# Expert inputs gathered through an inverse permutation; sort keys and bucket numbers computed in another way

## The edit

- `keys(0)` sums 25 one-hot planes with a tree of adds in place of one strided reduction.
- The bucket of each of the 416 tiles is found by two matmuls (starts turned into a column, then a sum over 24 partitions) in place of operations on one partition.
- 184 edge columns are placed by TensorE (before 168), 208 scattered in batches of 8 (before 224 in batches of 7).
- The node rows are stored in order. The inverse of `place_x` is made by 50 one-hot matmuls that accumulate in one bank, and each expert tile is gathered by GpSimd into three buffers. The scatter, its zero fill and the loads by the sync queue are gone.
- Eight steps of `edge_features` move between expert rounds 1 to 8 on VectorE, and TensorE's expert loop is unrolled.

```diff
-    KS = 168
+    KS = 184
-    SC = 7
+    SS = 8
+    XR = 3
...
-            with sp.Fori(0, TE // 2) as q:
-                sp.dma_start(routed_x[ds(q * (2 * P), 2 * P), :].rearrange("(p r) d -> p (r d)", r=2),
-                             wk(10816, 2 * D)).then_inc(rx_zero, 16)
...
-            sp.wait_ge(rx_in, 16 * 2 * NT)
+            for g in range(NG):
+                sp.wait_ge(xn_ok, g + 1)
+                sp.dma_start(rows_x[g * GC:(g + 1) * GC, :].rearrange("(t p) d -> p t d", p=P),
+                             XN3[:, g * GT:(g + 1) * GT, :]).then_inc(xn_out, 16)
+            sp.wait_ge(xn_out, 16 * NG)
+            sp.wait_ge(xn_tr, NG)
             sp.dma_start(b1_b, b10.rearrange("e h -> (e h)").unsqueeze(0).to_broadcast([P, NX * H0])).then_inc(bias_in, 16)
-            for b in range(2):
-                sp.dma_start(xt[b], routed_x[b * P:(b + 1) * P, :]).then_inc(xt_in[b], 16)
...
-            pool.wait_ge(xn_ok, NG)
-            pool.wait_ge(place_ok, 1)
-            for t in range(NT):
-                for k in range(2):
-                    pool.indirect_dma_start(routed_x, bass.IndirectOffsetOnAxis(ap=place_x[:, k, t:t + 1], axis=0),
-                                            XN_all[:, t * D:(t + 1) * D], None).then_inc(rx_in, 16)
+            pool.wait_ge(xn_out, 16 * NG)
+            pool.wait_ge(inv_ok, 1)
+            for i in range(TE):
+                if i >= XR:
+                    pool.wait_ge(xt_tr, i - XR + 1)
+                pool.indirect_dma_start(xt[i % XR], None, rows_x,
+                                        bass.IndirectOffsetOnAxis(ap=idx_x[:, i:i + 1], axis=0)
+                                        ).then_inc(xt_in[i % XR], 16)
...
+            def buckets_mm(w):
+                pe.wait_ge(starts_step, 4 * w + 1)
+                pe.matmul(bank[6][0:NB - 1, 300:301], totals[0:1, 4, 1:NB], ones[0:1, 0:1], start=True, stop=True
+                          ).then_inc(starts_step, 1)
+                pe.wait_ge(starts_step, 4 * w + 3)
+                pe.matmul(bank[4][0:1, 0:T], ones[0:NB - 1, 0:1], begun, start=True, stop=True
+                          ).then_inc(starts_step, 1)
+
             totals_mm(1)
+            pe.wait_ge(masks_step, 3)
+            buckets_mm(0)
             for b in range(2):
...
             table(0, relations, lambda: totals_mm(2))
+            buckets_mm(1)
...
+            for c in range(2 * NT):
+                pe.wait_ge(inv_oh, c + 1)
+                pe.matmul(bank[7][:, 0:TE], inv_soh[c % 4], inv_toh[:, c, :], start=(c == 0),
+                          stop=(c == 2 * NT - 1)).then_inc(inv_mm, 1)
...
             expert_round(0, False)
-            with pe.Fori(1, ER - 1) as j:
+            for j in range(1, ER - 1):
                 expert_round(j, False)
...
-                step.done(dve.tensor_reduce(bucket_f, onehot_b.rearrange("p (b c) -> p c b", c=EC), AX, ALU.add))
+                if w == 0:
+                    for half in (12, 6, 3, 1):
+                        step.done(dve.tensor_tensor(onehot_b[:, 0:half * EC], onehot_b[:, 0:half * EC],
+                                                    onehot_b[:, half * EC:2 * half * EC], ALU.add))
+                        step.settle()
+                    step.done(dve.tensor_tensor(onehot_b[:, 0:EC], onehot_b[:, 0:EC],
+                                                onehot_b[:, 2 * EC:3 * EC], ALU.add))
+                    step.settle()
+                    step.done(dve.tensor_tensor(bucket_f, onehot_b[:, 0:EC], onehot_b[:, 24 * EC:25 * EC], ALU.add))
+                else:
+                    step.done(dve.tensor_reduce(bucket_f, onehot_b.rearrange("p (b c) -> p c b", c=EC), AX, ALU.add))
...
-                bucket_of_tiles(T, NB, arena[0:1, 0:T * (NB - 1)], arena[0:1, T * NB:T * NB + T],
-                                bucket_row[w][:, 0:T])
+                dve.memset(pause[:, 1:2], 0.0).then_inc(starts_step, 1)
+                dve.wait_ge(starts_step, 4 * w + 2)
+                step.done(dve.tensor_copy(start_col, bank[6][0:NB - 1, 300:301]))
+                step.settle()
+                dve.tensor_scalar(begun, iota_tile[0:NB - 1, 0:T], start_col, None, ALU.is_ge).then_inc(starts_step, 1)
+                dve.wait_ge(starts_step, 4 * w + 4)
+                step.done(dve.tensor_copy(bucket_row[w][:, 0:T], bank[4][0:1, 0:T]))
+                step.settle()
...
-            last.then_inc(place_ok, 1)
+            step.done(last)
+            step.settle()
+
+            dve.wait_ge(xn_out, 16 * NG)
+            step.done(dve.tensor_scalar(inv_i[0], place_x[:, :, :], P - 1, None, ALU.bitwise_and))
+            step.done(dve.tensor_scalar(inv_i[1], place_x[:, :, :], 7, None, ALU.logical_shift_right))
+            step.done(dve.tensor_scalar(inv_id, iota_b[:, :], float(P), node_id[:, 0:1], ALU.mult, ALU.add))
+            step.settle()
+            step.done(dve.tensor_copy(inv_slot, inv_i[0]))
+            step.done(dve.tensor_copy(inv_tile, inv_i[1]))
+            step.settle()
+            step.done(dve.tensor_tensor(inv_toh, iota_tile[:, 0:TE].unsqueeze(1).to_broadcast([P, 2 * NT, TE]),
+                                        inv_tile.rearrange("p k t -> p (k t)").unsqueeze(2)
+                                        .to_broadcast([P, 2 * NT, TE]), ALU.is_equal))
+            step.settle()
+            for c in range(2 * NT):
+                if c >= 4:
+                    dve.wait_ge(inv_mm, c - 3)
+                dve.tensor_scalar(inv_soh[c % 4], iota_p[:, :], inv_slot[:, c // NT, c % NT:c % NT + 1],
+                                  inv_id[:, c % NT:c % NT + 1], ALU.is_equal, ALU.mult).then_inc(inv_oh, 1)
+            dve.wait_ge(inv_mm, 2 * NT)
+            dve.tensor_copy(idx_x[:, :], bank[7][:, 0:TE]).then_inc(inv_ok, 1)
...
+            def row_bit(k):
+                one = bits[1 + k % 2]
+                step.done(dve.tensor_scalar(one, bits[0], k, 1, ALU.logical_shift_right, ALU.bitwise_and))
+                step.settle()
+                step.done(dve.tensor_scalar(features3[:, :, 2 * k], one, -BIG, None, ALU.mult))
+                step.done(dve.tensor_scalar(features3[:, :, 2 * k + 1], one, BIG, -BIG, ALU.mult, ALU.add))
...
             expert_round(0, False)
-            with dve.Fori(1, ER - 1) as j:
+            for k in range(8):
+                expert_round(1 + k, False)
+                row_bit(k)
+            column_tiles()
+            with dve.Fori(9, ER - 1) as j:
                 expert_round(j, False)
```

More of the change, by code:

```diff
@@ L109, in program @@
     sorted0 = nc.dram_tensor("sorted_edges", (P * T + P * EC, 2), I32, kind="Internal").ap()
-    routed_x = nc.dram_tensor("routed_nodes", (TE * P, D), F32, kind="Internal").ap()
+    rows_x = nc.dram_tensor("node_rows", (NT * P, D), F32, kind="Internal").ap()
     routed_y = nc.dram_tensor("routed_outputs", (TE * P, D), F32, kind="Internal").ap()
@@ L192, in program @@
         place_x = sb("place_x", [P, 2, NT], I32)
+        idx_x = idx0[:, 0:TE]
         expert_row = sb("expert_row", [1, TE + 2], I32)
@@ L276, in program @@
         hot_count = wk(10280, NX * NT)
+        inv_i = [wk(10480 + a * 2 * NT, 2 * NT).bitcast(I32).rearrange("p (k t) -> p k t", k=2) for a in range(2)]
+        inv_slot, inv_tile = [wk(10480 + a * 2 * NT, 2 * NT).rearrange("p (k t) -> p k t", k=2) for a in (2, 3)]
+        inv_id = wk(10480 + 8 * NT, NT)
+        inv_toh = wk(5120, 2 * NT * TE).rearrange("p (c t) -> p c t", t=TE)
+        inv_soh = [wk(8192 + a * P, P) for a in range(4)]
         b1_b = wk(0, NX * H0)
-        xt = [wk(6400 + b * D, D) for b in range(2)]
+        xt = [wk(4096 + b * D, D) for b in range(XR)]
         xT = [wk(6912 + b * D, D) for b in range(2)]
@@ L285, in program @@
         prod = wk(8704, D)
+        start_col = arena[0:NB - 1, 0:1]
+        begun = arena[0:NB - 1, 64:64 + T]
         onehot_b = arena[:, 0:NB * EC]
@@ L326, in program @@
         places_ok = sem("places_ok")
+        starts_step = sem("starts_step")
         toh_ok = sem("toh_ok")
@@ L348, in program @@
         w_exp = sem("w_exp")
-        place_ok = sem("place_ok")
         experts_ok = sem("experts_ok")
-        rx_zero = sem("rx_zero")
-        rx_in = sem("rx_in")
+        xn_out = sem("xn_out")
+        inv_oh = sem("inv_oh")
+        inv_mm = sem("inv_mm")
+        inv_ok = sem("inv_ok")
         bias_in = sem("bias_in")
-        xt_in = [sem(f"xt_in{b}") for b in range(2)]
+        xt_in = [sem(f"xt_in{b}") for b in range(XR)]
         xt_tr = sem("xt_tr")
@@ L421, in program @@
         R1 = EC // 4 // BUF
-        assert KS % 4 == 0 and (EC - KS) % (2 * SC) == 0
+        assert KS % 4 == 0 and (EC - KS) % (2 * SS) == 0
         assert EC // 4 <= (rounds4 - 1) * BUF and (EC // 4) % BUF
-        scatters = (EC - KS) // (2 * SC)
+        scatters = (EC - KS) // (2 * SS)
         block = ctx.enter_context(nc.Block())
@@ L474, in _ @@
             store_table0(NT - 1, 0)
-            with sp.Fori(0, TE // 2) as q:
```

(29 more changed lines are left out.)

## What the kernel has to compute

```python
x = x + rgcn(layernorm(x), w, src, dst, edge_type, edge_weight)   # sum over edges of weight * h[src] @ W[type]
# first expert layer: every node goes to the 2 best of 8 experts
xn = layernorm(layernorm(x)) * gamma + beta
top_vals, top_idx = top_k(xn @ Wr + br, 2)
w = softmax(top_vals)
y_e = gelu(xn @ W1[e] + b1[e]) @ W2[e] + b2[e]                    # 256 -> 512 -> 256
x = x + sum over the two chosen e of w_e * y_e
x = x + gat(layernorm(x), src, dst, W, a_l, a_r)                  # attention over edges, grouped by src
x = x + dense_experts(layernorm(x), ...)                          # 8 experts, all nodes
```

## The kernel as it stood

| | before |
|---|---|
| median of 3 runs | 2948.65 us (2944.47 to 2948.89) |
| profiled execution | 2946.52 us |
| its span | 2944.8 us, 48712 instructions |
| TensorE busy | 2241.6 us (76%) |
| VectorE busy | 1818.1 us (62%) |
| ScalarE busy | 1363.7 us (46%) |
| GpSimd busy | 1389.8 us (47%) |

### Its profile

How to read it: one execution, slowest core, us unless ns; L and a number is a source line. 1 busy time by engine, 2 the same in 40 slices (tenths; PEclk the granted TensorE clock), 3 DMA queues, 4 the chain that set the end, 5 groups by cost and what they waited for, 6 DMA issues and landing times.

```text
span 2944.8 us, 48712 instructions
## 1 busy us (share of the span) xinstructions
PE 2241.6 (76%) x12729; PEld 1538.1 (52%) x12730; DVE 1818.1 (62%) x4076; ACT 1363.7 (46%) x2800; POOL 1389.8 (47%) x1533
## 2 busy tenths in 40 slices
PE   0088977677776333999468885888888799999998
PEld 0044434334333232666256664666666567777776
DVE  3989988888888771444549997666666632212212
ACT  0076646666666200222366663555555433433433
POOL 1277757777777234000668885777777500000000
PEclk9999989999999556999765555888888799999999
DMA  2056005443333202221621111333333400000000
GB/s 65 0 229 233 1 22 161 145 127 100 97 99 101 30 32 105 62 62 57 197 71 47 47 47 38 107 106 107 106 106 107 82 1 9 0 9 9 0 9 8
DMA packets 119190, 216.50 MB, mean 74 GB/s; under 512 B 31050, under 2 KB 79840, under 8 KB 115680
## 3 DMA queue, kind: packets, MB, share of 16 engines
q0 software_dynamic: 51904, 123.31, 15.4%
q1 hardware_dynamic: 67232, 92.62, 9.4%
HBM read 160.58 MB, written 55.26 MB: 73 GB/s over the span
## 4 chain that ended last, share of the span: by engine, by line
PE 32%; POOL 24%; DVE 21%; issue 14%; DVEq 4%; DMA 3%; ACT 1%; SPq 1%; ACTq 0%; POOLq 0%
POOL arena L604 13%; PE banks L927 12%; PE banks L955 6%; DVE work L1578 5%; POOL arena L652 5%; DVE X L1699 4%; PE banks L880 4%; PE banks L865 3%; POOL routed_nodes L637 2%; DVE work L1686 2%; POOL arena L662 2%; PE banks L767 1%; DVE work L1577 1%; POOL work L604 1%; DVE work L1530 1%
## 5 line engine op out<-in xcount | busy, mean ns | idle before, releaser
L604 POOL DMA_INDIRECT work<-relation_table,idx x416 | 396.7, 954 | 167.3 <-issue 137.8
L604 POOL DMA_INDIRECT arena<-gat_table,idx x416 | 394.2, 948 | 149.7 <-issue 126.0
L782 PE MATMUL banks<-work 128*128 128x416 f16 x1624 | 342.2, 355 | 156.2 <-DVE work L1578 152.3
L1212 ACT ACTIVATE work<-iota_tile,early 128x416 f16<-128x416 f16 x378 | 238.7, 632 | 236.7 <-PE banks L782 226.7
L1298 ACT ACTIVATE arena<-banks,bn_t,bn_s 128x320 f32<-128x320 f32 x320 | 196.3, 616 | 313.3 <-PE banks L927 313.0
L782 PEld LDWEIGHTS banks<-work 128*128 128x128 f16 x1624 | 127.5, 100 | 363.6 <-DVE work L1578 204.3
L1076 PE MATMUL banks<-arena 128*128 128x260 f32 x832 | 298.4, 502 | 24.7 <-DVE work L2097 16.9
L616 POOL DMA_INDIRECT sorted_edges<-early x224 | 224.5, 1002 | 178.4 <-DVE early L1554 107.7
L1973 DVE SCALAR_TENSOR_TENSOR X<-banks,wf,X 128x256 f32 (+1 forms) x200 | 88.9, 480 | 350.0 <-PE banks L955 350.0
L1578 DVE SCALAR_TENSOR_TENSOR work<-banks,early 128x256 f16<-128x256 f32 (+1 forms) x560 | 301.5, 593 | 0.0
L2018 DVE TENSOR_REDUCE work<-banks 128x1024 f32 (+1 forms) x208 | 247.4, 1216 | 13.2 <-PE banks L1036 11.8
(11 more groups left out here) (308 smaller groups left out, 3912.6 us busy)
## 6 DMA issues: line engine op xcount, KB each, us to landing
relation_table<-work SPq DMA_DIRECT2D x25, 1024.0 KB, 3.9
work<-column_rows SPq DMA_DIRECT2D x104, 128.0 KB, 2.9
arena<-in_L_ffn_W_dram SPq DMA_DIRECT2D x16, 512.0 KB, 5.0
routed_nodes<-work SPq DMA_DIRECT2D x29, 256.0 KB, 3.0
work<-routed_nodes SPq DMA_DIRECT2D x58, 128.0 KB, 2.0
routed_outputs<-work SPq DMA_DIRECT2D x58, 128.0 KB, 1.7
work<-relation_table,idx POOLq DMA_INDIRECT x416
arena<-gat_table,idx POOLq DMA_INDIRECT x416, 2.8
```

The costliest lines, as they stand in the source:

```text
L604: pool.indirect_dma_start(dest[c][u], None, table, bass.IndirectOffsetOnAxis(ap=idx[:, at:at + 1], axis=0)).then_inc(arrived[c], 16)
L782: mm = pe.matmul(bank[at + f][:, 0:T], slot_oh[u][:, f * P:(f + 1) * P], tile_oh[u], start=(first and u == 0), stop=(last and u == 3))
L1212: step.done(act.activation(away[u - 1], iota_tile[:, :], ACT.Abs, scale=-1.0, bias=tiles[:, ds(j * 4 + u, 1)]))
```

## Timing with the edit

Faster: a run takes 1.7% less time than it did.

The changed kernel takes 2897.23 us (median of 4 runs, 2894.64 to 2898.52) against 2948.06 us for the kernel before on the same chip (2944.47 to 2948.89): a ratio of 0.9828, 95% interval 0.9817 to 0.984. It is 50.8 us faster; 2894 us had been forecast. Its profiled execution took 2896.57 us.

A forecast was written before the change was run, and what follows sets the result against it. Two places, each bounded by a serial chain ahead of the gathers or the expert layers: 2948.65 - 14.5 (keys and sort) - 45 (routing) + 5 (moved bits) = 2894 us, expected between 2874 and 2916.

The forecast's parts named there:

- The keys: Keys and sort on VectorE: faster reduction and bucket numbers, more sort groups; net 14.5 us saved at the first gather.
- the second bucket matmul: Second keys: their matmuls stand behind TensorE's table, which ended about 11 us before the sort began; they gain less.
- The balance between TensorE's columns and the scatters: Sort: 46 groups in place of 42 give back 15 us on VectorE; 16 fewer scatters only keep GpSimd ahead.
- The routing: From place_x to first expert bias: inversion by matmuls, then gathers; about 44 us where it was near 89, 45 saved.
- the instruction at 1154.40 us of the kernel before: Routing in the kernel before: TensorE was said to turn the first nodes at 1154.40 us.
- The bits in the expert rounds: Expert rounds: eight moved bits take 2.7 us each where TensorE needs VectorE soon; 5 us charged in all.
- The way to the other side: Expert stage runs at the half clock because the wait ahead changed; about 3140 us; slower was given 0.03.

## Review

### Why the prediction was right

**The keys: right, a little short.** The prediction took VectorE's single line of work, priced the tree of adds at 10 us for 17.62, the bucket numbers at 4.5 for 21.6, and had the sort of the edges begin 30 us earlier and last 15 longer, 14.5 saved at the first gather of table rows. The tree took 10.9, the bucket numbers 3.3, the sort began 31.9 us earlier and 46 groups took 174.6 us, 3.80 each. The gather came 16.9 us earlier, and place_x (the place of each node copy) 19.0. With the old keys, bucket numbers and 168 columns put back the kernel took 2918.1 us, 20.9 more. That the second bucket matmul would wait behind the table was foreseen and is there: 11.85 us idle on VectorE.

**The balance between TensorE's columns and the scatters: right in the sum, half the reason.** The prediction said that VectorE alone carries this stretch and that 16 scatters fewer only keep GpSimd ahead. As the changed kernel stands, that is so: VectorE sorts until 401.76, GpSimd's last scatter starts at 384.90. What it left out is how near the scatters come without the move: with 168 columns in the changed kernel VectorE was done 12.2 us sooner and then idled 14.95 us for the scattered edges, the first gather came 2.8 us later, and the time rose from 2897.23 to 2902.64 us. With the faster keys and 168 columns GpSimd ends last, and the 16 columns moved from the longer line to the shorter. In the kernel before the same move made it 2961.12 us, 14.4 slower, since there VectorE ended last by itself.

**The routing: right, and the main cause.** Between place_x and the first expert bias lay 88.6 us, filled by 50 scatters and a load back. The prediction put one-hot products and gathers in their place, about 5 us on VectorE, 22 on TensorE, and 44 to the first bias. It was 4.4, 21.6 and 41.1. One reading was off, without weight in the sum: the instruction at 1154.40 us of the kernel before, taken for the first turning of nodes, is the first expert layer, and the turning began at 1152.95. The 47.5 us won there (45 forecast) are the largest term of the measured 50.8. The routing alone, with the old keys, bucket numbers and 168 columns, made the kernel 28.6 us faster. The 47.5 us have two sources: with the edge-feature work put back ahead of the expert rounds, the first bias came 62.3 us after place_x, so inverting the places on chip and gathering is worth 26.3, and the other 21.2 are VectorE's work that now runs inside the rounds, where most of it is paid again.

**The bits in the expert rounds: the step that was mis-sized.** "I charge 5" was the term for the eight feature bits moved into the expert rounds. The expert stage went from 247.9 to 266.0 us, 18.1 more, and 15.5 of them go away when the bits and column tiles are put back. Read from the trace: a round with a bit takes 9.73 us in place of 8.55, about 8.2 us for the first seven; the eighth, with the column tiles behind it and VectorE's way into the loop, holds TensorE up by 5.6; after that wait of 5.64 us TensorE runs at the half clock for some 4 us, 2.5 more; and the first tile costs 2.0 more, since TensorE idles some 6 us around the first bias and then works at the half clock, where before that wait was 1.2 us and the clock had risen by the second tile. The prediction had priced the bits alone and left out the column tiles, the loop's entry and the clock. With all of it back ahead of the rounds the stage took 250.5 us and the kernel 2903.63: the move is still worth 6 us, because it takes 21.2 off the way in. The 2.6 us left over 247.9 bound what the gathers by GpSimd and TensorE's unrolled loop can cost, and the slow first tile, which stays, accounts for 2.1 of them. How the 15.5 us divide among bits, column tiles, the loop's entry and the clock was read from the trace and not tried one by one.

**The way to the other side did not come.** It was that the whole expert stage runs at the half clock, which would have made about 3140 us. The granted clock was 0.50 in the stage's first microseconds and for about 4 us at 1188, and 1.00 for nearly all the rest.

Together: 19.0 us up to place_x, 47.5 to the first bias, 18.1 given back, 1.9 behind it, 50.3 us of span, against 14.5, 45, 5 and 54.5 in the forecast.

### What to carry to other kernels

When two engines feed a meeting point, a shift of work between them is worth what the later of the two makes of it after the rest of the change, not before: the same 16 columns made one kernel 14.4 us slower and the other some 5 faster. When work is moved from an idle stretch into a loop that another engine limits, look at what stands behind it in its queue: some 2.5 us of VectorE work per round cost 1.2 us of TensorE here, although VectorE was busy only 42% of the time in the rounds without it (1200 to 1250 us) and 58% with it, and the last piece, with the column tiles and the entry to VectorE's loop, cost most, 5.6 us and 2.5 more at the half clock behind it. Scattering all rows and reading them back put the whole round trip ahead of the first tile; a permutation inverted on chip leaves only gathers, of which the first alone stands ahead of the first tile. That took the way from place_x to the first bias from 88.6 to 62.3 us, with no work moved.

### What the runs showed of the hardware

- The reduction over 9,800 fp32 elements with a stride of 392 elements took 17.62 us, 1.80 ns each; one over 9,984 contiguous elements, on one partition (the row below, from the kernel before), took 10.54, 1.06 ns each; an fp32 `tensor_tensor` over 9,800 on 128 partitions took 10.36, 1.06 ns each; the six adds of the tree took 10.9 us for 9,408, 1.16 ns each. The Trainium skill, "VectorE: DVE Perf Modes", section "The perf-mode tier table", puts `tensor_reduce` and fp32 `tensor_tensor` both at 1x. The trace agrees for the contiguous one, which runs at the rate of the fp32 `tensor_tensor`; the strided one is 1.7 times slower here. The two reductions differ in the number of partitions too, and no run takes stride and partitions apart.

```profile
132.05 10.54 DVE L1480 TENSOR_REDUCE arena<-arena 1x416 f32<-1x9984 f32 x1
```

- TensorE was busy in 21.59 of the 21.60 us of the inversion, with 100 passes of 58 columns at 0.216 us, and its granted clock stayed 0.50, the 1.2 GHz level, from beginning to end. The Trainium skill, "TensorE: Matmul & The Clock Gate", section "What's actually happening", says that the default state is throttled and activity releases it; in this stretch busy time in the profile did not, while in the expert rounds the clock rose, to 1.00 between 1098 and 1110 us.
- After a wait of 5.64 us TensorE's next eight passes took 3.78 us in place of 1.99, at a granted clock of 0.50, and by 1194.46 they took 1.89 again. By the rule of the Trainium skill just named, an idle engine falls back to the low level; the trace agrees.
